# Inverse row sums widened on GpSimd and transposed twice; the channel maximum as elementwise maxima of absolute values from ScalarE

**Trace summary.** One profiled execution on the slowest core, in us unless ns is written; L12 is line 12 of the kernel. 1 busy time (PEld: TensorE's weight loads), 2 busy tenths in 40 slices (PEclk: granted clock), 3 DMA queues, 4 the chain that ended last, 5 costly groups with the idle time before them and its releaser, 6 DMA issues.

```text
span 2312.9 us, 44244 instructions
## 1 busy us (share of the span) xinstructions
PE 2151.6 (93%) x14347; PEld 1200.8 (52%) x14408; DVE 2103.1 (91%) x3437; ACT 1778.2 (77%) x3306; POOL 478.0 (21%) x528
## 2 busy tenths in 40 slices
PE   3899999999999999999999999999999999999864
PEld 2455555555555555555555555555555555555432
DVE  3588999998989899898989999898998989999987
ACT  4748888887878788787878878787887878888642
POOL 1320222220222221122221122222012222211122
PEclk9999999999999999999999999999999999999977
DMA  6335444344454444454434545444454543433320
GB/s 228 101 83 106 110 90 107 84 101 97 97 116 87 86 104 96 89 114 96 102 79 100 111 89 114 84 104 89 97 101 102 112 87 91 102 96 87 78 69 19
DMA packets 612595, 225.76 MB, mean 98 GB/s; under 512 B 575456, under 2 KB 575456, under 8 KB 611808
## 3 DMA queue, kind: packets, MB, share of 16 engines
q1 hardware_dynamic: 609712, 214.00, 42.0%
q10 hardware_dynamic: 2608, 8.39, 0.9%
HBM read 62.96 MB, written 16.78 MB: 34 GB/s over the span
## 4 chain that ended last, share of the span: by engine, by line
PE 84%; DVE 9%; issue 4%; DMA 2%; ACT 1%; SPq 0%; DVEq 0%
PE gen L426 15%; PE gen L427 14%; PE gen L428 14%; PE sim_ps L484 10%; PE gen L602 9%; PE gen L594 8%; PE pv_ps L509 7%; PE pv_ps L495 3%; PE gen L519 2%; DVE probs L1036 1%; DVE late L1099 1%; DVE late L1114 1%; DMA late<-in_L_ffn_w 1%; DVE wT L999 1%; DVE amaxc L1127 1%
## 5 line engine op out<-in xcount | busy, mean ns | idle before, releaser
L1333 POOL TENSOR_TENSOR late<-late,sc 128x1024 f32<-128x1024 f32 x126 | 310.5, 2487 | 472.3 <-ACT sc L821 472.3
L729 ACT ACTIVATE sim_ps<-sim_ps,nmax 128x512 f32<-128x512 f32 x512 | 337.2, 659 | 29.7 <-DVE nmax L1031 27.6
L810 ACT ACTIVATE late<-late,cb,cw 128x256 f32<-128x256 f32 x512 | 277.1, 591 | 106.4 <-DVE late L1099 49.0
L1031 DVE TENSOR_REDUCE nmax<-sim_ps 128x2 f32<-128x1024 f32 x256 | 308.8, 1206 | 47.7 <-issue 29.8
L1036 DVE SCALAR_TENSOR_TENSOR probs<-sim_ps,probs 128x1024 f16<-128x1024 f32 x256 | 310.1, 1211 | 7.8 <-ACT probs L736 7.8
L594 PE MATMUL gen<-xqT,wT 128*128 128x256 bf16 x2048 | 264.7, 276 | 43.6 <-issue 39.3
L484 PE MATMUL sim_ps<-k,q 64*128 64x512 f32 x1024 | 298.1, 660 | 3.8 <-DVE probs L1036 2.5
L736 ACT ACTIVATE probs<-sim_ps 128x1024 f16<-128x1024 f32 x256 | 262.1, 1024 | 8.1
L1305 POOL TENSOR_SCALAR nve<-nmv 128x2 f32<-128x2 f32 x32 | 6.2, 193 | 1222.2 <-DVE nmv L1014 1222.2
L594 PEld LDWEIGHTS gen<-xqT,wT 128*128 128x128 bf16 x2048 | 200.9, 99 | 99.8 <-issue 50.1
L602 PE MATMUL gen<-wT,late 128*128 128x512 bf16 x963 | 222.7, 385 | 19.3 <-DVE late L1099 8.3
(11 more groups left out here) (126 smaller groups left out, 4024.4 us busy)
## 6 DMA issues: line engine op xcount, KB each, us to landing
cin<-in_ctx SPq DMA_DIRECT2D x32, 512.0 KB, 3.9
xin<-in_x SPq DMA_DIRECT2D x32, 512.0 KB, 4.6
late<-in_x SPq DMA_DIRECT2D x32, 512.0 KB, 4.6
out<-late SPq DMA_DIRECT2D x64, 256.0 KB, 2.7
late<-in_L_ffn_w ACTq DMA_DIRECT2D x1, 4096.0 KB, 22.8
pT<-probs SPq DMA_TRANSPOSE x256, 3.9
wT<-in_L_xattn_Wkv SPq DMA_DIRECT2D x1, 2048.0 KB, 12.3
late<-in_L_ffn_w ACTq DMA_DIRECT2D x1, 2048.0 KB, 8.6
```

Source lines behind the costliest of these rows:

```text
L729: nc.scalar.activation(sim_ps[:, s % 2, h, :], sim_ps[:, s % 2, h, :], ACT.Exp, bias=nmax[:, s % 2, h:h + 1], accum_out=psums[:, s // 2 % ...
L810: nc.scalar.activation(y[:, c, :], u[:, j % 4, c % 2, 1:S + 1], ACT.Identity, bias=cb[:, c:c + 1], scale=cw[:, c, 1:2]) \
L1031: nc.vector.tensor_reduce(nmax[:, s % 2, :], sim_ps[:, s % 2, :, :], AX.X, ALU.max, negate=True).then_inc(sig.max_ready, 1)
L1333: nc.gpsimd.tensor_tensor(part, part, sc2[:, :].rearrange("p (o n) -> p o n", o=1).broadcast_to([P, 4, S]), ALU.mult) \
```

**Timings so far.**

- time, median of 3: 2313.43 us (2312.48 to 2316.78)
- the profiled execution: 2314.7 us, span 2312.9 us
- mean granted TensorE clock: 0.974
- TensorE busy: 2151.6 us (93%)
- VectorE busy: 2103.1 us (91%)
- ScalarE busy: 1778.2 us (77%)
- GpSimd busy: 478.0 us (21%)
- chain that ended last: TensorE 84%, VectorE 9%, issue 4%, DMA 2%, ScalarE 1%

**Computes.**

```python
def attention(x, latents):                       # per head, 8 heads of 64
    sim = q @ k.T; sim = sim - sim.max(-1)
    attn = softmax(sim, axis=-1)                 # exp(sim) / row sum
    return (attn @ v) @ Wout
def act_quant(x):
    scale = 127.0 / clip(max(abs(x), axis=-1), 1e-05)
    return clip(round(x * scale), -128, 127) / scale
def ffn(x):                                      # 512 -> 2048 -> 512
    h = bit_linear(x, w1)                        # act_quant(x) @ weight_quant(w1).T
    h = silu(depthwise_conv1d(h) + conv_b)       # 3 taps along the tokens
    return bit_linear(h, w2)                     # act_quant(h) @ weight_quant(w2).T
x = x + tanh(g_xattn) * attention(x, layernorm(x))
x = x + tanh(g_ffn) * ffn(layernorm(x))
```

**Change tried.** Two things are done. First, GpSimd writes the four inverse sums of each token as 64 equal columns each into `inverse`, a 128 x 256 tile, and TensorE transposes its two halves into the PSUM region where four float32 matmuls wrote before. Second, ScalarE writes the absolute values of each quarter of `y` (four channel groups, 128 x 1024) after SiLU; VectorE takes three elementwise maxima of 128 x 1024, one of 128 x 512 and one of 128 x 256 in place of the two reductions. The new buffers lie on `hq` and `osb`. The written order of work on all engines and the rotation of the PSUM banks are changed with it; of the new orders only the places of the new work are shown.

```diff
@@ buffers @@
+        yabs = late[:, o - CT * S // 2:o].rearrange("p (i c n) -> p i c n", i=2, c=4)
+        gmax = late[:, o:o + 4 * S].rearrange("p (c n) -> p c n", c=4)
...
@@ TensorE @@
             def spread_inverse(b, k, pair):
-                if at(b, 0) and pair == 0:
-                    pe.wait_ge(sig.wmean_ready, 2)
-                pe.wait_ge(sig.rinv_ready, PAIRS * b + pair + 1)
-                if due(PAIRS * b + pair):
-                    pe.wait_ge(sig.o_scaled, PAIRS * b + pair)
+                pe.wait_ge(sig.inverse_cols, PAIRS * b + pair + 1)
                 for qt in range(TT):
-                    for h in range(2):
-                        mm = nc.tensor.matmul(pv_ps[DH * h:DH * h + DH, S + qt * P:S + (qt + 1) * P],
-                                              rinv[:, pair % 2, qt, h:h + 1].broadcast_to([P, DH]), identf[:, :], start=True, stop=True)
+                    mm = nc.tensor.transpose(pv_ps[:, S + qt * P:S + (qt + 1) * P], inverse[:, qt * P:(qt + 1) * P], identf[:, :])
                 mm.then_inc(sig.inverse_psum, 1)
...
-                pe.wait_ge(sig.amaxc_ready, TT * (b + 1))
+                pe.wait_ge(sig.amaxc_ready, b + 1)
...
@@ ScalarE @@
+            def magnitude(b, k, i):
+                act.wait_ge(sig.silu_done, 4 * b + i + 1)
+                if i == 0:
+                    if due(b):
+                        act.wait_ge(sig.amaxc_ready, b)
+                    if due(16 * TT * b):
+                        act.wait_ge(sig.out_stored, 16 * TT * b)
+                elif i < 3:
+                    if due(TT * b):
+                        act.wait_ge(sig.f2_psum, TT * b)
+                else:
+                    act.wait_ge(sig.group_max, 3 * b + 1)
+                dst = yabs[:, (i - 1) % 2, :, :] if i else gmax[:, :, :]
+                nc.scalar.activation(dst, y[:, 4 * i:4 * i + 4, :], ACT.Abs).then_inc(sig.abs_ready, 1)
...
+                if a:
+                    kv_hi(*a, 3)
+                if d:
+                    silu(*d, 2)
+                    magnitude(*d, 0)
+                    magnitude(*d, 1)
+                    magnitude(*d, 2)
+                    silu(*d, 3)
+                if a:
                     v_hi_(*a, 0)
-                if d:
-                    middle_tap(*d, 6)
-                if a:
-                    kv_hi(*a, 3)
-                if b:
+                if b:
+                    out_hi(*b, 0)
                     exp(*b, 4)
-                if d:
-                    silu(*d, 0)
-                    middle_tap(*d, 7)
-                    silu(*d, 1)
...
+                if d:
+                    magnitude(*d, 3)
                 if b:
                     exp(*b, 5)
-                if a:
-                    q_copy(*a, 0)
...
@@ VectorE @@
+                if due(PAIRS * b + pair - 1):
+                    dve.wait_ge(sig.inverse_cols, PAIRS * b + pair - 1)
                 nc.vector.reciprocal(rinv[:, pair % 2, :, :], psums[:, pair % 2, :, :]).then_inc(sig.rinv_ready, 1)
...
-            def channel_max(b, k, half):
-
-                dve.wait_ge(sig.silu_done, 4 * (b + 1))
+            def group_max(b, k, i):
+                dve.wait_ge(sig.abs_ready, 4 * b + i + 2)
+                if due(3 * b + i):
+                    dve.wait_ge(sig.group_max, 3 * b + i)
+                nc.vector.tensor_tensor(gmax[:, :, :], gmax[:, :, :], yabs[:, i % 2, :, :], ALU.max).then_inc(sig.group_max, 1)
+
+            def channel_max(b, k):
+                dve.wait_ge(sig.group_max, 3 * (b + 1))
+                nc.vector.tensor_tensor(gmax[:, 0:2, :], gmax[:, 0:2, :], gmax[:, 2:4, :], ALU.max).then_inc(sig.pair_max, 1)
+                dve.wait_ge(sig.pair_max, b + 1)
                 if due(b):
                     dve.wait_ge(sig.amax_psum, b)
-                r = slice(half * P, (half + 1) * P)
-                nc.vector.tensor_reduce(amaxc[:, r], y[:, :, r].rearrange("p c n -> p n c"), AX.X, ALU.max, apply_absolute_value=True) \
-                    .then_inc(sig.amaxc_ready, 1)
+                nc.vector.tensor_tensor(amaxc[:, :], gmax[:, 0, :], gmax[:, 1, :], ALU.max).then_inc(sig.amaxc_ready, 1)
...
+                if a:
+                    v_lo_(*a, 0)
+                if d:
+                    group_max(*d, 0)
+                    group_max(*d, 1)
+                if c:
+                    first_scale(*c)
+                if d:
+                    group_max(*d, 2)
                 if b:
                     out_lo(*b, 0)
-                if c:
-                    x1_moments(*c)
-                if b:
-                    scores_max(*b, 5)
                     probs_lo(*b, 4)
-                if d:
...
@@ GpSimd @@
+            def inverse_wide(b, k, pair):
+                pool.wait_ge(sig.rinv_ready, PAIRS * b + pair + 1)
+                if due(PAIRS * b + pair):
+                    pool.wait_ge(sig.o_scaled, PAIRS * b + pair)
+                pool.sem_inc(sig.passed, 1)
+                nc.gpsimd.tensor_scalar(inverse[:, :].rearrange("p (g o) -> p g o", o=DH),
+                                        rinv[:, pair % 2, :, :].rearrange("p t h -> p (t h)").rearrange("p (g o) -> p g o", o=1).broadcast_to([P, 2 * TT, DH]),
+                                        1.0, 0.0, ALU.mult, ALU.add).then_inc(sig.inverse_cols, 1)
...
-                n, a, c, d, e = (batch(t, par, lag) for lag in (-1, 0, 2, 3, 4))
+                n, a, b, c, d, e = (batch(t, par, lag) for lag in (-1, 0, 1, 2, 3, 4))
                 if e:
-                    hidden_scaled(*e, 1)
                     hidden_scaled(*e, 2)
                 if a:
                     x_deviation(*a)
+                if c:
+                    inverse_wide(*c, 3)
                 if e:
                     hidden_scaled(*e, 3)
-                if c:
-                    x1_deviation(*c)
+                if b:
+                    inverse_wide(*b, 0)
                 if n:
                     ctx_deviation(*n)
+                if b:
+                    inverse_wide(*b, 1)
+                if c:
+                    x1_deviation(*c)
+                if b:
+                    inverse_wide(*b, 2)
                 if d:
                     hidden_scaled(*d, 0)
+                    hidden_scaled(*d, 1)
 
             iterations(pool, iteration)
 

```

More of the change, by code:

```diff
@@ L207, in build @@
             rinv_ready = sem("rinv_ready")
+            inverse_cols = sem("inverse_cols")
             inverse_psum = sem("inverse_psum")
@@ L241, in build @@
             silu_done = sem("silu_done")
+            abs_ready = sem("abs_ready")
+            group_max = sem("group_max")
+            pair_max = sem("pair_max")
             amaxc_ready = sem("amaxc_ready")
@@ L262, in build @@
         USES = [
[L263 to L272, removed]
+            ("q", 1, 1, 1, sig.q_ready, 2, 2), ("v", 2, 1, 0, sig.v_lo, 4, 3), ("f1", 5, 3, 1, sig.u_ready, 8, 6),
+            ("v", 3, 1, 2, sig.v_lo, 4, 4), ("f2", 0, 4, 0, sig.out_ready, 2, 1), ("xT", 0, 0, 1, sig.zT_ready, 8, 6),
+            ("xT", 1, 0, 0, sig.zT_ready, 8, 8), ("f1", 6, 3, 2, sig.u_ready, 8, 7), ("f1", 7, 3, 1, sig.u_ready, 8, 8),
+            ("f2", 1, 4, 0, sig.out_ready, 2, 2), ("wo", 0, 2, 2, sig.x1_ready, 2, 1), ("wo", 1, 2, 0, sig.x1_ready, 2, 2),
+            ("v", 0, 0, 1, sig.v_lo, 4, 1), ("v", 1, 0, 2, sig.v_lo, 4, 2), ("k", 0, 0, 0, sig.k_ready, 4, 1),
+            ("k", 1, 0, 1, sig.k_ready, 4, 2), ("k", 2, 0, 0, sig.k_ready, 4, 3), ("amax", 0, 3, 0, sig.am2_ready, 1, 1),
+            ("d1", 0, 2, 1, sig.dq1_ready, 1, 1), ("q", 0, 0, 2, sig.q_ready, 2, 1), ("ctxT", 0, -1, 0, sig.zT_ready, 8, 2),
+            ("s2", 0, 3, 1, sig.sc2_ready, 1, 1), ("f1", 0, 2, 2, sig.u_ready, 8, 1), ("f1", 1, 2, 1, sig.u_ready, 8, 2),
+            ("f1", 2, 2, 0, sig.u_ready, 8, 3), ("f1", 3, 2, 2, sig.u_ready, 8, 4), ("k", 3, 0, 1, sig.k_ready, 4, 4),
+            ("ctxT", 1, -1, 0, sig.zT_ready, 8, 4), ("f1", 4, 2, 2, sig.u_ready, 8, 5),
         ]
@@ L389, in iteration @@
                 if c:
+                    transpose_probs(*c, 4)
+                    transpose_probs(*c, 5)
                     transpose_probs(*c, 6)
                     transpose_probs(*c, 7)
-                if b:
-                    transpose_probs(*b, 0)
+                if n:
+                    load_ctx(*n)
                 if c:
@@ L396, in iteration @@
                 if b:
+                    transpose_probs(*b, 0)
                     transpose_probs(*b, 1)
+                if e:
+                    store(*e, 0)
+                    store(*e, 1)
                 if n:
-                    load_ctx(*n)
+                    load_x(*n)
                 if b:
@@ L606, in iteration @@
                 n, a, b, c, d, e = (batch(t, par, lag) for lag in (-1, 0, 1, 2, 3, 4))
-                if d:
-                    f1(*d, 3)
                 if b:
                     sim(*b, 1)
+                    q(*b, 1)
+                    v(*b, 2)
                 if c:
```

(218 more changed lines are left out.)

68 lines of the change are left out of this document (4 added, 64 removed).

**After the run.** Slower: a run takes 3.4% more time than it did.

The kernel with the change takes 2391.94 us (median, 2390.56 to 2395.21), against 2315.11 us for the kernel before on the same chip: a ratio of 1.0338, 95% interval 1.0325 to 1.035. It is slower by 77 us. The profiled execution has a span of 2389.2 us against 2312.9.

The account below looks back on a forecast made before the run. The prediction took TensorE, busy 389.2 of 400 us, to set the loop's pace. From 2313.4 us it took 38 (spread), 2 (less waiting) and 3 (end of the last row), giving 2270 us, range 2238 to 2302 us.

Parts of the forecast that it names:

- that VectorE is off the path, so its side can only bring something: Channel maximum on VectorE: off the path; at least 2.3 us a row gained, perhaps 3 us at the last row's end.
- the cost of the channel maxima: VectorE, each row: two reductions of 3.69 us go; the elementwise maxima replacing them cost at most about 5.1 us.
- that GpSimd is 21% busy, so its four small writes fit: GpSimd, each row: at 21% busy it has room for the four small writes; no time was added for them.
- TensorE saves on the spread of the inverse sums: TensorE's chain, per pair of heads: two transposes take 0.30 us where the spread took 0.59 us.
- The saving of 38 us over the rows: TensorE on the path: 4 x 0.29 = 1.2 us less in each row, 38 us over 32 rows.
- 70.8 us for the time of a row: Loop: the same spread of inverse sums returns after 1110.83 - 1040.04 = 70.8 us, taken as one row.
- The way to be slower that was named: ScalarE's absolute-value burst delays exponentials 3.1 us; TensorE stalls on score buffers; 1.9 us a row slower, 2375 us; slower: 0.10.
- A later inverse, behind GpSimd's multiplications: Inverse sums handed over through GpSimd: coming later, they would act like the absolute-value burst, making rows slower; no separate size.
- the 43 us that the prediction had summed: Whole kernel: 38 us from TensorE's spread, 2 for less waiting, 3 at the last row's end, off 2313.4 us.

Follow-up runs that it names:

- the inverse part alone: Kernel before, in its written order, with only the first part added (GpSimd widens the inverse sums, TensorE transposes twice): 2305.98 us, ratio 0.9965.

**Why the prediction was wrong.**

- **The main cause.** The change was forecast to bring 1.9% and cost 3.4%, because GpSimd's 2.35 us multiplications, which scale a quarter of the hidden values each, came to stand beside VectorE instructions that they stop. Beyond the median of their groups, VectorE's instructions lost 181 us, 52 us before the change; with the multiplications cut to a stub they lost 9. With one multiplication moved one place in GpSimd's order and nothing else changed, the third tap of the convolution lost none of its 61 us and the kernel took 2329.66 us in place of 2391.94; with two VectorE instructions moved as well it took 2300.16 us, less than the 2314.41 us of the kernel before.
- **Why it reached the end.** In the stretch looked at, GpSimd's new writing of an inverse sum waited 3.29 us for VectorE, and the multiplication behind it in GpSimd's order started only at 1053.29 us. It held a third tap until after 1055.8 us. The maximum of the scores stood behind the taps, ScalarE waited 3.55 us for it with a copy of queries behind the exponentials, and TensorE waited 1.95 us for the PSUM bank of that copy. The next scores then ran at the lower clock, 2.08 us for 1.06. The same wait of TensorE came 12 times from 400 to 2000 us, in every second row. The move of the one multiplication nearly ended it (23.3 us of waiting became 1.8), the clock stood at its lower level for 141.2 us in place of 223.5, and the rows took 62 us less, more than the 51 us by which the change had lengthened them.
- **The step that failed: that VectorE is off the path, so its side can only bring something.** The forecast took the cost of the channel maxima from durations of their shapes, and they were right (1.22, 0.66 and 0.43 us, together 4.7 us a row where up to 5.1 was allowed). It never asked what the new orders put beside what, and so had no term for VectorE's standstills. VectorE was 94.6% busy in the loop before, so a delay of 2 us in a row had little idle time to go into. One number of the kernel before could have warned: the conversion of the hidden values to bfloat16 had a mean of 979 ns and a median of 683 ns.
- **The step that failed second: that GpSimd is 21% busy, so its four small writes fit.** They fit on average (0.41 us each) and not in order. One of the first row stood behind 30 us of weight rounding, TensorE waited 24.3 us for it, and the first row came 29.9 us late; what makes up the other 5.6 us is open. With the inverse part alone in the old orders the same wait was 16.7 us and the start 15.5 us late.
- **The step that held in kind: TensorE saves on the spread of the inverse sums.** The chain has 0.37 us or less for the two transposes of a pair of heads where 0.30 was forecast and 0.59 stood before. The saving of 38 us over the rows was mis-sized: the inverse part alone brought 24 us in the rows (2046.6 us against 2071.0 from the first row to the last), 8 us net of its start.
- **A misread row.** The prediction took 70.8 us for the time of a row. The rows alternate: a stall of 3.7 us at the loop's turn falls into every second one, and 31 rows took 2071.0 us, 66.8 us each. The sum did not hang on it.
- **The way to be slower that was named** was three absolute-value passes of ScalarE in a burst that hold back the exponentials, at 2375 us. It was near in time and wrong in cause for this order. With both parts put into the order of before, the kernel took 2377.49 us, and there TensorE waited for a PSUM bank that ScalarE freed late and not for the exponentials. A later inverse, behind GpSimd's multiplications, was named too: in the old orders TensorE waited 13.6 us for it from 400 to 2000 us with the inverse part alone; in the changed kernel 24.3 of its 25.2 us of waiting were the one wait at the start.
- **What the change is worth without the meetings.** With the multiplications cut to a stub in both kernels, the changed one took 2242.87 us (a single run) and the unchanged one 2284.92 us. The 42 us between them are close to the 43 us that the prediction had summed, partly by chance: in the rows the difference is 69 us, and the start takes 29 back.
- The Trainium skill, page "SBUF — State Buffer", section "Who interferes with whom", says that a VectorE instruction with two SBUF inputs contends with a GpSimd instruction that reads SBUF, that a single-source one in a two-port mode does too, and that the later one blocks fully. The traces agree: the taps and the low part (two SBUF inputs) took up to 2.58 and 2.17 us, the conversion up to 2.89 us, while the product with one input in PSUM kept 0.68 us and the reduction from PSUM 1.21 us beside the same multiplication. That the conversion runs in such a mode is not shown directly; it takes 0.68 us for 1024 elements where the maximum over as many takes 1.22 us.

**What to carry to other kernels.**

Before changing the written order of VectorE or GpSimd, list which VectorE instructions read two SBUF tiles or convert one, compare their minimum, median and maximum duration (656, 682 and 2889 ns for the conversion here; the mean alone hides it), and put the long GpSimd instructions beside VectorE instructions that read PSUM. An engine with 21% busy time is not free for a hand-over: look for the longest run of work that stands ahead of it in its order, above all at the start. And price a change by what it puts next to what, and not only by what it adds and removes.

**What the runs showed of the hardware.**

- A GpSimd multiplication of 128 x 1024 float32 (2.35 us) stopped a VectorE instruction of 0.42 us until it ended, so that it took 2.17 us. In the changed kernel this befell all 91 instructions of the taps, the low part and the conversion that started during one, and none of the 97 with an input in PSUM. GpSimd's own mean did not rise (2446 ns, 2487 ns before).
- What such a meeting costs depends on where in the multiplication it falls: the conversion lost 0.67 us on average in the kernel before, where it started 1.46 us into it (median), and 2.07 us in the kernel after, where it started 0.08 us into it.
- After a gap of TensorE of some 2 to 4 us in this kernel the next scores took 2.08 us for 1.06; the changed kernel spent 223.5 us at the lower clock, the unchanged one 122.6 us, and the changed one with the multiplications cut 99.5 us.
